# Degrees by additions, h turned and multiplied between layer 0's sums, and P and the last product in three rounded products

**Trace summary.** One profiled execution on the slowest core, in us unless ns is written; L12 is line 12 of the kernel. 1 busy time (PEld: TensorE's weight loads), 2 busy tenths in 40 slices (PEclk: granted clock), 3 DMA queues, 4 the chain that ended last, 5 costly groups with the idle time before them and its releaser, 6 DMA issues.

```text
span 1446.5 us, 20064 instructions
## 1 busy us (share of the span) xinstructions
PE 1266.0 (88%) x4424; PEld 739.3 (51%) x4424; DVE 1021.7 (71%) x1900; ACT 577.6 (40%) x1462; POOL 712.4 (49%) x873
## 2 busy tenths in 40 slices
PE   4859899078898898959998989999999889997998
PEld 2534444033333333428875444544554578885775
DVE  8798253078899899850267268888898898888432
ACT  0211311066666620112011168888888723334210
POOL 0577777767787735766672166666666100000000
PEclk9989999589999998979999999999999899998999
DMA  8932512020000044443222367777776200002220
GB/s 336 335 127 67 196 53 75 23 103 19 17 26 17 10 169 167 124 155 101 87 90 98 131 208 218 232 226 222 230 223 217 57 1 0 1 0 84 73 91 35
DMA packets 87239, 167.90 MB, mean 116 GB/s; under 512 B 16108, under 2 KB 44654, under 8 KB 84628
## 3 DMA queue, kind: packets, MB, share of 16 engines
q1 hardware_dynamic: 59044, 102.19, 21.0%
q0 software_dynamic: 25472, 59.97, 13.7%
q10 hardware_dynamic: 2672, 5.11, 1.2%
HBM read 115.97 MB, written 51.25 MB: 116 GB/s over the span
## 4 chain that ended last, share of the span: by engine, by line
PE 44%; issue 17%; DVE 12%; DMA 12%; POOL 10%; DVEq 2%; POOLq 1%; ACT 0%; ACTq 0%; SPq 0%
DMA arena<-p_rows,gidx 9%; POOL cell_rows L690 9%; PE pb L1090 7%; PE pb L1206 6%; PE pb L1198 6%; PE pb L1385 5%; PE pb L1288 3%; PE pb L1356 3%; PE pb L1358 3%; PE pb L1357 3%; DVE arena L1632 2%; DMA cell_rows<-tiles,gidx 2%; PE pb L1172 2%; DVE arena L1437 1%; DVE arena L1616 1%
## 5 line engine op out<-in xcount | busy, mean ns | idle before, releaser
L801 POOL DMA_INDIRECT arena<-p_rows,gidx x184 | 189.7, 1031 | 66.9 <-issue 60.4
L736 POOL DMA_INDIRECT dst_rows<-ering,gidx x168 | 167.7, 998 | 102.5 <-issue 73.6
L690 POOL DMA_INDIRECT cell_rows<-tiles,gidx x168 | 168.3, 1002 | 67.9 <-issue 40.2
L1288 PE MATMUL pb<-arena 128*128 128x512 f32 x368 | 190.1, 599 | 5.4 <-ACT arena L961 5.4
L1632 DVE TENSOR_TENSOR arena<-pb,arena 128x384 f32 x272 | 151.8, 558 | 26.5 <-PE pb L1172 24.2
L1090 PE MATMUL pb<-ws,tiles 128*128 128x512 f32 (+1 forms) x360 | 146.5, 555 | 12.3 <-ACT tiles L823 12.3
L1741 DVE TENSOR_TENSOR arena<-pb,arena 128x512 f32<-128x512 f32 x184 | 124.3, 685 | 40.1 <-DMA arena<-p_rows,gidx 38.1
L1172 PE MATMUL pb<-arena 128*128 128x384 f32 x272 | 105.6, 515 | 45.5 <-POOL arena L743 45.4
L864 ACT ACTIVATE arena<-iota,free 128x128 f32<-128x128 f32 x272 | 94.3, 393 | 112.6 <-PE pb L1172 69.7
L1172 PE MATMUL pb<-tiles,arena 128*128 128x384 f32 x272 | 103.3, 506 | 19.7 <-DVE arena L1632 18.3
L1090 PEld LDWEIGHTS pb<-ws,tiles 128*128 128x128 f32 x360 | 67.3, 195 | 69.5 <-issue 53.5
(11 more groups left out here) (285 smaller groups left out, 2378.2 us busy)
## 6 DMA issues: line engine op xcount, KB each, us to landing
dst_rows<-arena SPq DMA_DIRECT2D x6, 2046.0 KB, 17.5
ering<-in_edge_attr_dram SPq DMA_DIRECT2D x41, 256.0 KB, 3.0
arena<-adj SPq DMA_DIRECT2D x10, 640.0 KB, 4.0
arena<-dst_rows SPq DMA_DIRECT2D x24, 264.0 KB, 2.8
arena<-wt_gru SPq DMA_DIRECT2D x48, 128.0 KB
ws<-dst_rows SPq DMA_DIRECT2D x22, 264.0 KB, 2.8
arena<-in_x_dram SPq DMA_DIRECT2D x18, 256.0 KB, 9.0
arena<-in_L_gnn_W_hh_dram SPq DMA_DIRECT2D x3, 1024.0 KB, 20.3
```

What stands on the lines that cost most here:

```text
L690: nc.gpsimd.indirect_dma_start(cell_rows[:, :], bass.IndirectOffsetOnAxis(gidx[:, SPAN * a + k:SPAN * a + k + 1], 0), cring[:, a, k], None ...
L736: nc.gpsimd.indirect_dma_start(dst_rows[:, :], bass.IndirectOffsetOnAxis(gidx[:, k:k + 1], 0), ering[:, k, :], None).then_inc(e_scattered[ ...
L801: nc.gpsimd.indirect_dma_start(rows[:, k, :], None, p_rows[:, :], bass.IndirectOffsetOnAxis(gidx[:, k:k + 1], 0)).then_inc(g_landed[k], 16)
L1288: nc.tensor.matmul(e_bank(k)[:], erowT[:, k % 4], w1e_sb, start=True, stop=True).then_inc(edge_mm, 1)
```

**Starting point.**

| what | before |
|---|---|
| time, median of 3 runs | 1444.81 us (1444.22 to 1449.42) |
| profiled execution, its own time | 1448.26 us |
| its span | 1446.5 us |
| PE (TensorE matmul) busy | 1266.0 us (88%) |
| DVE (VectorE) busy | 1021.7 us (71%) |
| ACT (ScalarE) busy | 577.6 us (40%) |
| POOL (GpSimd) busy | 712.4 us (49%) |
| layer 0's sums start | 526.66 us |
| sums `x1` of layer 1 start | 673.20 us |
| first store of P, last store of P | 796.3 us, 828.2 us |

**Computes.**

```python
deg = maximum(segment_sum(ones(dst.shape), dst, 1250), 1.0)
h = maximum(_layernorm(x), 0.0)
# layer 0: neighbours' mean and own row, each times a weight, then a layer norm
neigh_mean = segment_sum(h[src], dst) / deg[:, None]
x = x + layernorm(h @ W_self.T + neigh_mean @ W_neigh.T + bias) * gamma + beta
h = maximum(_layernorm(x), 0.0)
# layer 1: two convolutions with edge weights, 512 -> 256 -> 512 features
d = segment_sum(w, dst);  dinv = where(d > 0, rsqrt(d), 0)
x1 = relu(segment_sum((h @ W1)[src] * norm, dst) + b1)
x2 = segment_sum((x1 @ W2)[src] * norm, dst) + b2
x = x + x2 / norm_of_row(x2)
h = maximum(_layernorm(x), 0.0)
# layer 2: messages of edges, then a gated unit
m = relu(concat([h[src], edge_attr], 1) @ W1.T + b1) @ W2.T + b2
x = x + gru_and_norm(segment_sum(m, dst), h)
h = maximum(_layernorm(x), 0.0)
# layer 3
x = x + segment_sum(h[src] * edge_weight1, dst) @ W.T + b
```

**Change tried.** It does four things. The degrees are made by adding the ten blocks of a tile one after another, five tiles to an instruction, in place of a reduction for each tile, and all of both matrices' are done ahead of the first norm; `dinv` follows after tile 1, where it followed after tile 5. The turns of `h` and the products `g1` stand between the sums of layer 0, four and five tiles behind, and layer 1's first weight is loaded early into another buffer. P is made as three rounded products of high and low parts, and so is layer 3's product `y3`; ScalarE copies the high part of each turned tile and of the weights, and VectorE makes the low part by a subtraction.

```diff
-        DINV_AFTER = 5
+        DINV_AFTER = 1
+        BEHIND = 4
...
-            def degree(m, t):
-                return nc.vector.tensor_reduce(deg_parts[:, m, t], adj3[:, m, t * NT:(t + 1) * NT].rearrange("p s d -> p d s"),
-                                               AX_X, ALU.add)
+            def degree(m, group):
+                for s in range(1, NT):
+                    for n, part in enumerate(group):
+                        blocks_of = adj3[:, m, part.start * NT:part.stop * NT].rearrange("p (t s) d -> p t s d", s=NT)
+                        total = deg_parts[:, m, part]
+                        if s > 1:
+                            dve.wait_ge(step, chain[0] - len(group) + 1)
+                        chain[0] += 1
+                        ins = vtt(total, blocks_of[:, :, 0] if s == 1 else total, blocks_of[:, :, s], ALU.add)
+                        ins.then_inc(step, 1)
+                dve.wait_ge(step, chain[0])
...
+            halves = [slice(0, NT // 2), slice(NT // 2, NT)]
+            degree(0, halves)
+            dve.sem_inc(deg_ready, 1)
             dve.wait_ge(adj3_stored[0], 16)
             nc.vector.memset(xs[:, NT - 1], 0.0).then_inc(x_free, 1)
-            for t in range(6):
-                degree(1, t)
+            degree(1, halves)
+            dve.sem_inc(deg_ready, 1)
...
# TensorE, layer 0
+            for t in range(2, NT):
+                sum0(t, range(NT))
+                if t == 2:
+                    degrees(1)
+                if t >= BEHIND:
+                    turn_h1(t - BEHIND)
+                if t > BEHIND:
+                    linear_h1(t - BEHIND - 1)
+            for t in range(NT - BEHIND, NT + 1):
+                if t < NT:
+                    turn_h1(t)
+                linear_h1(t - 1)
...
# ScalarE, layer 0
+            nc.scalar.dma_start(w1_sb, w1_1.rearrange("(k p) f -> p k f", p=P)).then_inc(w_loaded, 16)
...
-                if t == 2 * KT - 1:
+                if t == 2 * KT:
                     act.wait_ge(for_dve, V[("y0", NT - 1)] + 1)
...
                 nc.scalar.activation(h[:, t], xs[:, t], ACT.Relu, ...).then_inc(h_ready, 1)
...
+                if t >= BEHIND:
+                    h1_turned(t - BEHIND)
+                if t > BEHIND:
+                    g1_scaled(t - BEHIND - 1)
+
+            nc.scalar.dma_start(vec[:, 0, 0:DH], ...).then_inc(vec_loaded, 16)
...
+            nc.scalar.dma_start(w2_sb, w2_1.rearrange("(k p) f -> p k f", p=P)).then_inc(w2_there, 16)
+            act.wait_ge(wt_stored[0], 16 * 4)
+            nc.scalar.dma_start(ws[:, 0].rearrange("p k f -> p (k f)"), wt_dram["w1h"]).then_inc(p_loaded, 16)
+            nc.scalar.dma_start(vec[:, 1], ...).then_inc(vec_loaded, 16)
+            for t in range(NT - BEHIND, NT + 1):
+                if t < NT:
+                    h1_turned(t)
+                g1_scaled(t - 1)
...
# TensorE, P and y3
+            def linear_parts(job, left_high, left_low, right_high, right_low):
+                b = to_dve(job)
+                for k in range(KT):
+                    nc.tensor.matmul(b[:], left_high[:, k], right_high[:, k], start=k == 0, stop=False)
+                    nc.tensor.matmul(b[:], left_high[:, k], right_low[:, k], start=False, stop=False)
+                    ins = nc.tensor.matmul(b[:], left_low[:, k], right_high[:, k], start=False, stop=k == KT - 1)
+                ins.then_inc(for_dve, 1)
...
-                linear(("y3", t), [(hT[:, t % 2], ws[:, 0])], D)
+                if t == 0:
+                    pe.wait_ge(w3_low, KT)
+                pe.wait_ge(agg_low_ready, t + 1)
+                linear_parts(("y3", t), hT_high[:, t % 2], agg_low[:, t % 2], ws_high[:, 1], ws_high[:, 0])
...
# VectorE, P
+            def low_h2(t):
+                dve.wait_ge(act_read, A[("h2T", t)] + 1)
+                vtt(h2T_low[:, t % 2], act_bank(("h2T", t))[:].rearrange("p (k n) -> p k n", k=KT),
+                    h2T_high[:, t % 2].bitcast(F32), ALU.subtract).then_inc(p_low, 1)
...
             dve.wait_ge(b1_loaded, 16)
             for t in range(NT):
+                if t + 1 < NT:
+                    low_h2(t + 1)
```

More of the change, by code:

```diff
@@ L127, in build_gnn @@
         over_rows = low.shape[1] + 6 * KT * D + 4 * D
+        turned_parts = sb_behind(low.shape[1] + 6 * KT * D, "turned_parts", [P, 2, 2, KT, P], F32R)
+        agg_low = sb_behind(2 * AW - 8 * D, "agg_low", [P, 2, KT, P], F32R)
         spare_high = sb_behind(over_rows, "spare_high", [P, 9, D], F32R)
@@ L260, in build_gnn @@
         y1 = tiles[:, 0:2]
-        w1_sb = ws[:, 1].rearrange("p k f -> p (k f)")[:, 0:KT * DH].rearrange("p (k f) -> p k f", k=KT)
+        w1_sb = spare[:, 0:KT * DH].rearrange("p (k f) -> p k f", k=KT)
         w2_sb = ws[:, 1].rearrange("p k f -> p (k f)")[:, KT * DH:KT * DH + 2 * D].rearrange("p (k f) -> p k f", k=2)
@@ L290, in build_gnn @@
         gates = rows[:, 0:4]
-        h2T = rows[:, 0:2].rearrange("p b (k n) -> p b k n", k=KT)
+        h2T_high, h2T_low = turned_parts[:, 0], turned_parts[:, 1]
+        w1h_high, w1h_low = gru_low[0], gru_low[1]
+        hT_high = high[:, 0:2].rearrange("p b (k n) -> p b k n", k=KT)
         acur[0] = 2 * AW - 8 * D
@@ L350, in build_gnn @@
         adj3_loaded = [sem(f"adj3_loaded{k}") for k in range(2)]
-        deg_ready = sem("deg_ready")
+        deg_ready, dinv_ready = sem("deg_ready"), sem("dinv_ready")
         w2_loaded, m_stored = sem("w2_loaded"), sem("m_stored")
@@ L364, in build_gnn @@
         h_ready = sem("h_ready")
-        w_loaded = sem("w_loaded")
+        w_loaded, w2_there = sem("w_loaded"), sem("w2_there")
         p_stored = [sem(f"p_stored{k}") for k in range(2)]
@@ L376, in build_gnn @@
         weight_high, weight_low = sem("weight_high"), sem("weight_low")
+        p_high, p_low = sem("p_high"), sem("p_low")
+        w3_high, w3_low, agg_low_ready = sem("w3_high"), sem("w3_low"), sem("agg_low_ready")
         part_turned, part_high, part_low = sem("part_turned"), sem("part_high"), sem("part_low")
@@ L396, in build_gnn @@
             act_jobs += ([("hsT", t)] if t < NT else []) + ([("zs", t - 1)] if t else [])
-        act_jobs += ["deg0", "deg1"]
-        h1_jobs = [("h1T", 0)]
+        h1_jobs = ["deg0", "deg1", ("h1T", 0)]
         for t in range(NT):
@@ L894, in _, with h1_turned, g1_scaled @@
             load_ys(1)
+            nc.scalar.dma_start(w1_sb, w1_1.rearrange("(k p) f -> p k f", p=P)).then_inc(w_loaded, 16)
+            def h1_turned(t):
+                if t >= 2:
+                    act.wait_ge(for_act, A[("g1", t - 2)] + 1)
+                copy_job(("h1T", t), flat(hT[:, t % 2]))
+            def g1_scaled(t):
+                act.wait_ge(for_act, A[("g1", t)] + 1)
+                if t == 0:
+                    act.wait_ge(dinv_ready, 1)
+                nc.scalar.activation(g1[:, t], act_bank(("g1", t))[:, 0:DH], ACT.Copy,
+                                     scale=dinv[:, t:t + 1]).then_inc(act_read, 1)
             for t in range(NT):
@@ L916, in _ @@
                     root("dinv", dinv[:])
[L919 to L933, removed]
+                if t >= BEHIND:
+                    h1_turned(t - BEHIND)
+                if t > BEHIND:
+                    g1_scaled(t - BEHIND - 1)
+            nc.scalar.dma_start(vec[:, 0, 0:DH], b1_1.rearrange("(a f) -> a f", a=1).to_broadcast([P, DH])).then_inc(vec_loaded, 16)
+            act.wait_ge(for_dve, V[("y0", NT - 1)] + 1)
+            act.wait_ge(norm_ready, NT)
+            nc.scalar.dma_start(w2_sb, w2_1.rearrange("(k p) f -> p k f", p=P)).then_inc(w2_there, 16)
+            act.wait_ge(wt_stored[0], 16 * 4)
+            nc.scalar.dma_start(ws[:, 0].rearrange("p k f -> p (k f)"), wt_dram["w1h"]).then_inc(p_loaded, 16)
+            nc.scalar.dma_start(vec[:, 1], b2_1.rearrange("(a f) -> a f", a=1).to_broadcast([P, D])).then_inc(vec_loaded, 16)
+            for t in range(NT - BEHIND, NT + 1):
+                if t < NT:
+                    h1_turned(t)
+                g1_scaled(t - 1)
             def turned1(t):
@@ L938, in turned1 @@
                 copy_job(("a1T", t), flat(a1T[:, t % 2]), DH)
+            act.wait_ge(p_loaded, 16)
+            for k in range(KT):
+                nc.scalar.copy(w1h_high[:, k], ws[:, 0, k]).then_inc(p_high, 1)
             turned1(0)
@@ L943, in _ @@
                     turned1(t + 1)
[L944 to L949, removed]
+                if t == NT - 1:
+                    act.wait_ge(for_dve, V[("a1", NT - 1)] + 1)
+                    copy_job(("h2T", 0), flat(h2T_high[:, 0]))
+                root(("n1", t), one_rstd[:])
+                root(("h2", t), one_rstd[:])
+            for t in range(1, NT):
                 if t >= 2:
                     act.wait_ge(for_dve, V[("p2", t - 2)] + 1)
[L952 to L956, removed]
+                copy_job(("h2T", t), flat(h2T_high[:, t % 2]))
             def turned_copy(c, k):
@@ L1053, in turned3 @@
```

(71 more changed lines are left out.)

**Forecast.** The prediction took TensorE to set the end where the change acts, though it also waits in layer 0. From 1444.8 us it took 25 (layer 0), 6 (layer 3) and 2 (P): about 1412 us, range 1402 to 1425 us.

**Outcome.** Faster: a run takes 1.7% less time than it did.

The changed kernel takes 1424.51 us (median of 4 runs, 1423.33 to 1426.33), the kernel before 1446.82 us on the same chip: a ratio of 0.9834, 95% interval 0.9812 to 0.9855. The profiled execution of the changed kernel took 1424.62 us.

What follows compares the result with a forecast made beforehand.

Steps and rivals of the forecast that it cites:

- The first norm starts 9 us sooner, since additions are cheaper than reductions: Layer 0's degrees: additions take 13.5 us a matrix in place of 22.7, so the first norm starts about 9 us sooner.
- The products of the first tiles vanish between the sums, and ScalarE's order costs 9 us at the end only: Layer 0: products of tiles 0 to 4 hide between sums; ScalarE's late copies from tile 5 on cost 9 us.
- The end of layer 0 costs 9 us: ScalarE copies tile 5 only behind the last norm, tiles 6 to 9 behind four DMA issues; 9 us charged.
- The four DMA issues: Layer 0's end: ScalarE copies tiles 6 to 9 only behind these, part of the 9 us charged.
- Layer 3 gives 6 us: Layer 3: twelve rounded products take 2.8 us where fp32 takes 3.44 us, 0.6 us a tile, 6 us in all.
- P gives 2 us, since its second product waits for VectorE to leave the last norm: P: the same 6 us to gain, but the second product's wait for VectorE takes most, leaving 2 us.
- The stages between only move: The stages between only move forward; GpSimd's scatter ends at 771 us, ahead of its new deadline.
- The strongest way to end slower: Strided additions no faster than reductions, ScalarE's order stalling TensorE after every sum, rounded products at 0.39 us: about 1470 us; slower: 0.02.

**Why the forecast had the direction right and promised half again too much.**

The main cause of the outcome: TensorE waits less in layer 0, and two products need less of its time. Layer 0 gave 12.4 us (7.7 of them from the degrees by additions), layer 3 6.6 us and P 4.0 us, together 23 of the 23.6 us by which the profiled span shrank. The time was predicted at 1412 us, 33 us less than before, and measured at 1424.5 us, 22 us less. What kept it there is a stall of 11.6 us in layer 0, made by the place of the first two copies in ScalarE's order.

- **The first norm starts 9 us sooner, since additions are cheaper than reductions.** Right in its cause, too large by 2 us. The additions took 13.3 us a matrix (predicted 13.5, before 22.7), but VectorE then waited 3.07 us for rows of `x`, which the forecast left out, so the first norm's read moved by 7.0 us, from 569.6 to 562.6 us. TensorE's wait of 7.0 us for a free bank disappeared. With this part alone, layer 0 took 7.7 us less than before. The Trainium skill, in "VectorE: DVE Perf Modes", section "Rules for kernel authors", calls `tensor_reduce` the slowest operation of this engine and advises restructuring. The trace agrees: 2.27 us a tile by reduction, 1.33 us by additions (13.3 us for ten tiles).
- **The products of the first tiles vanish between the sums, and ScalarE's order costs 9 us at the end only.** This step failed. The forecast took ScalarE to be free for the copies whenever TensorE had turned a tile, until the last tiles. But ScalarE also serves VectorE's norms, in a fixed order, and at the start VectorE is behind TensorE: at 575.8 us TensorE had summed tiles 0 to 4 and turned tile 0, while VectorE was only about to read the sum of tile 2. The copy of tile 0 was placed behind the ReLU of tile 4, which came at 593.4 us, and TensorE stood still for 9.8 us with a product at half pace behind it, 11.6 us in all. With the first two copies placed earlier, and nothing else changed, layer 0 took 122.7 us in place of 134.1, and the wait was gone. Layer 0 would then have given 24 us against the 25 predicted, of which the next stage gave 1.7 us back. The Trainium skill, in "TensorE: Matmul & The Clock Gate", section "Architectural detail: the array is 16× 32×32, not 1× 128×128", says that ScalarE's queue is strictly first in, first out. The trace agrees: ScalarE was idle 3 us at a time with the turned tile lying ready.
- **The end of layer 0 costs 9 us.** Near in size, not in all its causes. After the last sum TensorE waited 1.0 and 3.4 us for copies behind the last norms, and products and a turn at half pace cost 3.3 us more, 7.7 us together. The four DMA issues, which the forecast charged as well, cost TensorE nothing: they lasted from 645.24 to 647.1 us, the copy behind them came at 647.20 us, and TensorE was busy with a product until 650.2 us.
- **Layer 3 gives 6 us.** Right: 6.6 us. Rounded products started 0.23 us apart, twelve in 2.8 us, where fp32 took 3.44 us a tile; with fp32 put back, layer 3 took 114.0 us again, and VectorE's subtraction never held TensorE.
- **P gives 2 us, since its second product waits for VectorE to leave the last norm.** Half the gain was missed, and the wait stood elsewhere. The second product did start right behind VectorE's subtraction (782.29 us), but the first product ran until 781.6 us at half pace and hid that. TensorE waited 4.9 us ahead of the first product. With P put back to fp32, without subtractions, 3.4 us of this wait remained, so it is mostly ScalarE's copy behind the norm of tile 8 and only 1.5 us VectorE's. In the steady part a tile took 3.20 us in place of 3.87. The gain was 4.0 us. With P in fp32 the stage was 5.4 us longer than with the parts and 1.4 us longer than before the change: its start is slower, with a wait of 3.4 us and a first product of 6.6 us, where the kernel before had 2.8 and 5.4 us.
- **The stages between only move.** Right for the edges and the gated unit: 504.2 us against 504.3.
- **The strongest way to end slower** had three parts. Two did not come about: additions over strided blocks took 0.74 us each, and rounded products started 0.23 us apart. The third, that ScalarE's fixed order stalls TensorE after every sum, came true once, behind the sum of tile 5.

That 1424.5 us still lies at the edge of the predicted 1402 to 1425 us is luck: P and layer 3 gave 2.6 us more than predicted, and without that the stall would have put the time beyond it.

**What to carry to other kernels.**

When work is moved between the steps of a pipeline, draw the order of every engine it passes through, not only that of the engine it is meant to fill. A helper engine that takes its work in order is as late as the slowest thing ahead of it, and at the start of a stage that can be the work for a consumer which is several tiles behind, as many at most as there are banks, so the first items need other places in its order than the later ones. Read a partial gain by cutting the span at events that both kernels have: here the times on another chip varied by 30 us ahead of the change, and layer 0 by about 1 us between kernels with the same code there.

**What the runs showed of the hardware.**

A wait cost TensorE more than its own length, since the clock was lower behind it. Times by window of the changed kernel (core, window, length, busy time and count of each engine, clock, DMA share, GB/s):

```profile
575.40:585.00 9.60, 9.57 (x29) 4.50 (x27) 7.90 (x22) 1.42 (x4) 6.70 (x11) 1.00 0.35 101
585.00:594.80 9.80, 0.03 (x1) 0.06 (x1) 8.25 (x21) 2.71 (x6) 7.13 (x9) 0.64 0.45 133
594.80:606.80 12.00, 12.00 (x29) 6.51 (x30) 3.40 (x10) 2.07 (x5) 8.53 (x13) 0.87 0.37 112
606.80:639.60 32.80, 32.80 (x101) 17.45 (x99) 14.90 (x37) 4.88 (x13) 23.07 (x34) 1.00 0.38 114
```

The granted clock was at its full level (2.4 GHz) while the engine was busy, averaged 0.64 over the 9.8 us in which it did nothing, and was near the lower level (1.2 GHz) for the product behind: 0.54 from 594.80 to 598.30 us, where the product took 3.56 us in place of 1.73. A wait of 3.4 us had the same effect: the product behind it took 3.78 us, at a granted clock of 0.50.

The time ahead of the change varied by 30 us among the profiled executions, and one wait of GpSimd goes with it, the load of the sorted cells, which comes after all their scattered rows have landed. It took 4.8 us in the changed kernel's profile and 35.9 us in that with P alone in fp32, in this order:

```profile
POOL ering L729 <- DMA free<-cell_rows: 4.8, 1, 4.8
```

```profile
POOL ering L729 <- DMA free<-cell_rows: 35.9, 1, 35.9
```

This wait accounts for the whole difference: without it, layer 0's first sum would stand between 521.2 and 522.1 us in all six profiled executions. The layer 0 stages of the kernels with the same layer 0 code were 134.1, 133.1 and 132.8 us nonetheless. Why the load came late on that chip was not tried.
